# Exponentials of two blocks in one ScalarE instruction, in the first of two attention layers on eight cores

## The chip, the cores and the metric

One Trainium2 chip, a program on its 8 cores. Cores 2m and 2m+1 work on image m (of 4), each on one half of its positions; no core talks to another. The metric is the time on the device of the slowest core, in microseconds, lower is better. Names of engines: PE is TensorE (matmuls), DVE is VectorE, ACT is ScalarE, POOL is GpSimd, SP is the engine that starts the DMAs here.

## The reference

Two attention layers over x of shape (4, 256, 64, 64), so 4096 positions n of 256 channels per image. In the first, the softmax is taken over the whole 4096 x 4096 matrix of an image at once; in the second, over each row.

```python
# layer 0: 64 channels inside
energy = jnp.einsum('bcn,bcm->bnm', q, k)
att = jax.nn.softmax(energy.reshape(b, hw * hw), axis=-1).reshape(b, hw, hw)
out = jnp.einsum('bcm,bmn->bcn', v, att)
x = gamma[0] * (einsum('oc,bcn->bon', Wo, out) + bo) + x
...
# layer 1: 32 channels in q and k, 256 in v
attention = jax.nn.softmax(energy, axis=-1)
out = jnp.einsum('bcj,bij->bci', v, attention)
x = gamma[0] * out + x
```

## The kernel before

All products run in fp32r, and each operand is split into a rounded part (hi) and a remainder (lo), so a product is a sum of two or three.

**Layer 0.** A core computes all of its image's layer 0. The matrix of energies is cut into BLOCKS = 128 blocks of 128 rows twice over by 512 columns, kept as 128 x 1024: 8 chunks of 512 columns, in each U0 = 16 blocks. A block i goes through these steps, each on the engine named:

- energy0(i), PE, L556: 4 matmuls into one of three pairs of PSUM banks.
- evacuate0(i), DVE, L1153: the copy from PSUM into the block's place in the ring, and the maximum of each lane. After the last block of a chunk, L1158 reduces these to lane_max (16 numbers a lane to one), PE turns it over the lanes (turn_max, L566), and DVE takes the negated maximum of all (negate_max, L1163). Exponentials of a chunk can't start before that.
- exp0(i), ACT, L886: the exponential in place, with the maximum as bias and the sum of each lane as a second output; the sum takes a short instruction of its own (the reading of the accumulator).
- round0(i), L894 on ACT, L1209 on DVE or L1067 on POOL: the rounded part, to one of SLOTS = 4 places of phi. It waits until attend0(i - 4) is done.
- the remainder, block minus rounded part, to plo: on DVE (L1225) for odd i, on POOL (L1081) for even i, and on DVE for all once energies are over. POOL's waits for the one before it on DVE.
- attend0(i), PE, L575: 4 matmuls of the values with phi and plo.

In what follows the chunk's first block is 16m, and I write E(i), r(i), lo(i) and a(i) for exponential, rounding, remainder and attend0 of block i.

**What sets the order.** It is written out by hand: each engine has one loop over i from 0 to 127 (L629 for PE, L914 for ACT, L1060 for POOL, L1211 for DVE), and runs its instructions strictly in that order. The ring has RING = 21 places: two in the space of the values of layer 1, eight in xs (the input, which is loaded again later, L461), four in prob, six more of the values, one over the weights of layer 0. AHEAD = 19: at each even step i DVE evacuates blocks i + 19 and i + 20, PE computes energy0(i + 21) at step i ahead of attend0(i), ACT takes E(i + 1) and then r(i). Every eighth rounding (i % 8 == 7) is DVE's, the others ACT's; from LAST = 109 on they go in turn to ACT, POOL and DVE. At step 16m + 4 ACT also moves the result of the chunk before out of PSUM (L899).

**The end of layer 0.** Energies end at block 127. PE then has a(i) and seven projections project_out (L595, 4 matmuls each, WO_AT), four of whose results ACT moves to prob (L906). At step 111 POOL writes ones into two rows of ks (L1075), which layer 1 needs; the next rounding on POOL stands behind it. When all blocks are done, PE sums over the lanes and DVE makes the input of layer 1 (L1251).

**Layer 1** (from L661, L930, L1090 and L1273 on) isn't touched apart from what gives it its ones.

Of the kernel before, what the change touches and what calls it, by code (L numbers as in the profile page):

```python
# [24 lines left out]
F32 = mybir.dt.float32  # L25
# [26 lines left out]
IN_VALUES, IN_X, IN_PROB, IN_WEIGHTS = range(4)  # L52
# [22 lines left out]
ONES_AT = BLOCKS - AHEAD + 2  # L75
# [129 lines left out]
def build(nc, x, weights, wo0, percol, ident_d, out):  # L205
    ctx = ExitStack()
    with ctx:
        def sb(name, shape, dt):
            return ctx.enter_context(nc.sbuf_tensor(name, shape, dt))
# [35 lines left out]
        with nc.sbuf_tensor("ring_weights", [P, WIDE], F32) as ring_weights:  # L245
            pass
# [13 lines left out]
        ones = sb("ones", [P, 1], F32)  # L260
# [6 lines left out]
        sums = sb("sums", [P, BLOCKS], F32)  # L267
# [37 lines left out]
        def ring(i):  # L305

            kind, index = PLACES[i % RING]
            if kind == IN_VALUES:
                return ring_values[:, index, :]
            if kind == IN_X:  # L310
                return xs[:, index, :, :].rearrange("p k n -> p (k n)")
            return prob[:, index, :] if kind == IN_PROB else ring_weights[:, :]
# [137 lines left out]
        def _(sp):  # L450
# [8 lines left out]
            sp.dma_start(wo0s[:], wo0).then_inc(wo_loaded, 16)  # L459

# [33 lines left out]
        def _(pe):  # L494
# [134 lines left out]
            for i in range(BLOCKS):  # L629
                if i + AHEAD < BLOCKS and (i + AHEAD) % U0 == U0 - 1:  # L630
                    turn_max((i + AHEAD) // U0)
                if i + E_AHEAD < BLOCKS:
                    energy0(i + E_AHEAD)
                if i in WO_AT:
                    project_out(WO_AT[i])
                if i == BLOCKS - 1:

                    pe.wait_ge(lanes_sum, 1)
                    pe.wait_ge(s0_out, NC - 1)
                    mm(ps[:, 0, 0:1], ones[:, 0:1].to_broadcast([P, P]), lane_sum[:, 0:1],  # L640
                       start=True, stop=True).then_inc(sum_full, 1)
                attend0(i)
# [186 lines left out]
            pe.wait_ge(ones_set, 1)  # L829
# [5 lines left out]
        def _(act):  # L835
# [45 lines left out]
            def exp0(i):  # L881
                n, u = divmod(i, U0)
                if u == 0:

                    act.wait_ge(neg_set, n + 1)
                nc.scalar.activation(ring(i), ring(i), ACT.Exp, bias=neg_max[:, n:n + 1],  # L886
                                     accum_out=sums[:, i:i + 1]).then_inc(s0_exp, 1)

            def round0(i):
                act.wait_ge(s0_exp, i + 1)  # L890
# [19 lines left out]
            exp0(1)  # L910
# [110 lines left out]
        def _(pool):  # L1021
# [38 lines left out]
            for i in range(BLOCKS):  # L1060
                if hi_on(i) == ON_POOL:
                    pool.wait_ge(s0_exp, i + 1)
# [6 lines left out]
                if i == ONES_AT:  # L1069

                    pool.wait_ge(s0_energy, BLOCKS)
                    pool.wait_ge(*hi_done(max(j for j in range(i) if hi_on(j) == ON_POOL)))
                    pool.wait_ge(*lo_done(max(j for j in range(i) if lo_on_pool(j))))
                    settled(pool)
                    nc.gpsimd.memset(ks[K1:K1R, :].bitcast(F32), 1.0).then_inc(ones_set, 1)  # L1075
                    pool.wait_ge(ones_set, 1)
# [39 lines left out]
        def _(dve):  # L1116
# [88 lines left out]
            def round0(i):  # L1205
                dve.wait_ge(s0_exp, i + 1)
# [4 lines left out]
            for i in range(BLOCKS):  # L1211
# [15 lines left out]
                last = i - 1 + AHEAD  # L1227
# [251 lines left out]
```

## Time and profile before

| | us |
|---|---|
| median of 3 runs | 621.66 (621.44 to 621.87) |
| the profiled execution | 622.41 |
| its span, slowest of 8 cores (core 0) | 620.6 |
| spans of the 8 cores | 618.5 to 620.6 |
| PE busy, of the span | 582.1 (94%) |
| DVE busy | 500.0 (81%) |
| ACT busy | 487.2 (78%) |
| POOL busy | 270.4 (44%) |
| chain that ended last, by engine | PE 50%, ACT 30%, DVE 10%, waiting for nothing that shows 8% |

The shares are means over stages with different limits, so the stage must be looked at by itself. Layer 0's loop runs from 57 us to about 316 us of the span. In the rows of the timeline below the columns are: start in us, length in us, engine, line, operation, output<-input with their shapes; in brackets the time for which the engine was idle before it, and what ended that. Instructions on one engine overlap by about 0.1 us, so the step from one start to the next is a little shorter than the length printed. In the rows by stretch, each engine has its busy time in us and, in brackets, its instructions, in the order PE, PEld (weight loads), DVE, ACT, POOL; then the clock that TensorE was granted as a share of full speed, the busy share of the DMA engines, and GB/s. In the rows by line: count, then busy us and the mean ns of one, then idle us before them.

### The profile page before, as it was taken

The page shows a single profiled execution, that of the slowest core. Times are in us where ns is not written, and L with a number is a line of the kernel's source. Part 1 is how long each engine was busy: PE and PEld are TensorE (multiplying, and loading weights), DVE is VectorE, ACT ScalarE, POOL GpSimd, SP SyncE. Part 2 cuts the span into 40 slices and gives each one's busy share as a digit, 9 for nine tenths or more (in the row PEclk, how much of TensorE's full clock was granted, in tenths as well). Part 3 has the DMA queues.
Part 4 walks back from the last instruction along what each step waited for, and adds up shares of the span by engine and source line. Part 5 has one row for each costly group of instructions (what it writes and reads, how often), then busy time and mean ns, then how long its engine had stood idle before and what let it go on. Part 6 is the DMA issues. An engine that isn't in the chain of part 4 may idle for free.

```text
span 620.6 us, 7119 instructions; the slowest of 8 cores (618.5 to 620.6 us)
## 1 busy us (share of the span) xinstructions
PE 582.1 (94%) x2510; PEld 455.0 (73%) x2510; DVE 500.0 (81%) x629; ACT 487.2 (78%) x663; POOL 270.4 (44%) x124
## 2 busy tenths in 40 slices
PE   4998999999999999997998989899999999998996
PEld 3776777777777777765666878687788878886885
DVE  3798999999999999999889886867666778775334
ACT  4886999999999999998966545355788878885652
POOL 0862466656565666665225615655566610000000
PEclk9999999999999999997998999899999999999999
DMA  8200000000000000008100000000010001202000
GB/s 247 78 2 1 0 1 0 3 0 1 0 2 0 1 0 2 1 20 213 39 1 1 1 1 0 1 1 1 0 18 1 1 0 35 51 18 51 2 0 35
DMA packets 5364, 12.86 MB, mean 21 GB/s; under 512 B 1232, under 2 KB 1488, under 8 KB 5328
## 3 DMA queue, kind: packets, MB, share of 16 engines
q1 hardware_dynamic: 5328, 12.40, 7.6%
q8 instruction: 20, 0.33, 0.2%
q14 instruction: 16, 0.13, 0.1%
HBM read 10.29 MB, written 2.11 MB: 20 GB/s over the span
## 4 chain that ended last, share of the span: by engine, by line
PE 50%; ACT 30%; DVE 10%; issue 8%; DMA 1%; POOL 1%; SPq 0%; DVEq 0%; POOLq 0%
PE ps L743 27%; ACT phi L894 14%; ACT xs L886 6%; ACT ring_values L886 5%; PE ps L737 4%; PE ps L649 4%; PE ps L506 3%; PE ps L575 3%; ACT prob L886 3%; PE ps L556 2%; PE ps L595 2%; PE ps L702 2%; DVE plo L1349 2%; DVE xs L1251 1%; DVE first_neg L1257 1%
## 5 line engine op out<-in xcount | busy, mean ns | idle before, releaser
L575 PE MATMUL ps<-phi,v_low 128*128 128x512 f32 x256 | 108.6, 424 | 11.3 <-POOL plo L1081 7.3
L995 ACT ACTIVATE phi<-ps 128x1024 fp32r<-128x1024 f32 x64 | 65.6, 1025 | 65.8 <-PE ps L737 65.7
L1349 DVE TENSOR_TENSOR plo<-prob,phi 128x1024 fp32r<-128x1024 f32 x64 | 85.0, 1328 | 34.1 <-ACT prob L1002 34.1
L556 PE MATMUL ps<-ks,qs 128*128 128x512 f32 x256 | 102.6, 401 | 1.0 <-DVE v_low L1127 0.8
L575 PE MATMUL ps<-plo,v_low 128*128 128x512 f32 x256 | 102.0, 399 | 0.0
L556 PE MATMUL ps<-v_low,qs 128*128 128x512 f32 x256 | 101.2, 395 | 0.0
L1263 DVE TENSOR_REDUCE unit_neg<-ps 128x1 f32<-128x1024 f32 x48 | 58.7, 1223 | 47.6 <-PE ps L649 47.6
L1113 POOL TENSOR_TENSOR att<-att,prob 128x1024 f32<-128x1024 f32 x30 | 72.3, 2409 | 46.9 <-DVE plo L1349 46.9
L743 PE MATMUL ps<-phi,v_low 128*128 128x512 f32 x256 | 71.9, 406 | 3.7 <-DVE att L1411 1.9
L575 PEld LDWEIGHTS ps<-phi,v_low 128*128 128x128 f32 x256 | 49.0, 191 | 35.8 <-POOL plo L1081 17.9
L743 PE MATMUL ps<-phi,v_high 128*128 128x512 f32 x256 | 69.9, 396 | 0.0
L1081 POOL TENSOR_TENSOR plo<-xs,phi 128x1024 fp32r<-128x1024 f32 x21 | 50.6, 2410 | 43.5 <-DVE plo L1225 30.1
L1002 ACT ACTIVATE prob<-ps 128x1024 f32<-128x1024 f32 x64 | 65.3, 1021 | 0.0
L1153 DVE TENSOR_SCALAR_CACHE_REDUCE ring_values<-ps 128x1024 f32<-128x1024 f32 x50 | 60.5, 1220 | 5.1 <-PE ps L556 4.1
L1081 POOL TENSOR_TENSOR plo<-ring_values,phi 128x1024 fp32r<-128x1024 f32 x20 | 48.3, 2415 | 31.6 <-DVE plo L1225 17.7
L743 PEld LDWEIGHTS ps<-phi,v_low 128*128 128x128 f32 x256 | 49.4, 194 | 16.8 <-ACT phi L995 4.5
L1153 DVE TENSOR_SCALAR_CACHE_REDUCE xs<-ps 128x1024 f32<-128x1024 f32 x48 | 58.2, 1220 | 3.3 <-PE ps L556 2.5
L556 PEld LDWEIGHTS ps<-ks,qs 128*128 128x128 f32 x256 | 48.2, 188 | 14.6 <-DVE v_low L1127 1.7
L886 ACT ACTIVATE ring_values<-ring_values,neg_max 128x1024 f32<-128x1024 f32 x50 | 57.6, 1153 | 1.4 <-DVE neg_max L1163 1.4
L575 PEld LDWEIGHTS ps<-plo,v_low 128*128 128x128 f32 x256 | 49.1, 192 | 11.2 <-issue 1.7
L743 PEld LDWEIGHTS ps<-phi,v_high 128*128 128x128 f32 x256 | 48.0, 189 | 11.4
L556 PEld LDWEIGHTS ps<-v_low,qs 128*128 128x128 f32 x256 | 48.2, 188 | 10.6
(148 smaller groups left out, 1161.3 us busy)
## 6 DMA issues: line engine op xcount, KB each, us to landing
xs<-x_in SPq DMA_DIRECT2D x16, 512.0 KB, 6.2
y_out<-xs SPq DMA_DIRECT2D x8, 256.0 KB, 2.0
att<-z_dram SPq DMA_DIRECT2D x4, 256.0 KB, 5.9
att<-w_parts SPq DMA_DIRECT2D x1, 384.0 KB, 12.9
att<-w_parts SPq DMA_DIRECT2D x1, 256.0 KB, 5.4
wo0s<-w_o SPq DMA_DIRECT2D x1, 128.0 KB, 12.5
ident<-identity SPq DMA_DIRECT2D x1, 64.0 KB, 7.7
z_dram<-rzg SPq DMA_DIRECT2D x4, 2.0 KB, 2.5
```

What stands on the lines that cost most here:

```text
L556: last = mm(dst[:, j, :], qs[:, t * P:(t + 1) * P], k0[:, cols(n)], start=k0 is ks, stop=k0 is k0lo)
L575: last = mm(ps[:, n % 2, :], v0[:, 2 * u + j, :], part[:, i % SLOTS, j * BANK:(j + 1) * BANK], start=u == 0 and j == 0 and part is phi, st ...
L743: return mm(ps[:, 4 + k, :], v1(2 * u + j)[:, 0, lo, k * P:(k + 1) * P], part[:, u % SLOTS, j * BANK:(j + 1) * BANK], start=u == 0 and j = ...
L886: nc.scalar.activation(ring(i), ring(i), ACT.Exp, bias=neg_max[:, n:n + 1], accum_out=sums[:, i:i + 1]).then_inc(s0_exp, 1)
L894: nc.scalar.copy(phi[:, i % SLOTS, :], ring(i)).then_inc(hi_act, 1)
L995: nc.scalar.activation(phi[:, u % SLOTS, :].rearrange("p (k n) -> p k n", k=2), banks, ACT.Exp).then_inc(s1_hi, 1)
L1002: nc.scalar.activation(prob[:, u % SLOTS, :].rearrange("p (k n) -> p k n", k=2), banks, ACT.Exp).then_inc(s1_prob, 1)
L1081: nc.gpsimd.tensor_tensor(plo[:, i % SLOTS, :], ring(i), phi[:, i % SLOTS, :].bitcast(F32), ALU.subtract).then_inc(lo_pool, 1)
L1113: nc.gpsimd.tensor_tensor(zacc(n), zacc(n), prob[:, u % SLOTS, :], ALU.add).then_inc(s1_sum, 1)
L1153: nc.vector.tensor_scalar(ring(i).rearrange("p (j n) -> p j n", j=2), energy_banks(i), 1.0, None, ALU.mult, ALU.max, accum_out=rmax[:, i:i ...
L1263: nc.vector.tensor_reduce(unit_neg[:, g // GROUP % 2, i, w:w + 1], ps[:, bank:bank + 2, :].rearrange("p k n -> p (k n)"), AX.X, ALU.max, n ...
L1349: nc.vector.tensor_tensor(plo[:, u % SLOTS, :], prob[:, u % SLOTS, :], phi[:, u % SLOTS, :].bitcast(F32), ALU.subtract).then_inc(s1_lo, 1)
```

## The change

The exponentials of blocks i and i + 1 (i even) become one instruction over 128 x 2048, with one sum a lane for both. For that the places of both have to be neighbours, so the ring becomes 20 places in pairs (the place over the weights goes), AHEAD becomes 18 and energies run 20 blocks ahead. ACT takes the pair (i + 2, i + 3) at even step i ahead of r(i), but the first pair of a chunk only after the last rounding of the chunk before. Of 16 blocks DVE rounds one (i % 16 == 7) and ACT 15. turn_max moves behind energy0 in PE's step and belongs to the block after. LAST becomes 110. The ones come by a DMA out of a DVE-written tile of 128 x 64, started by SP after the last energy, in place of POOL's memset.

```diff
-PLACES = ([(IN_VALUES, 0), (IN_VALUES, 1)] + [(IN_X, n) for n in range(NC)] + [(IN_PROB, s) for s in range(SLOTS)]
-          + [(IN_VALUES, s) for s in range(2, VALUES_PLACES)] + [(IN_WEIGHTS, 0)])
+PLACES = ([(IN_VALUES, s) for s in range(VALUES_PLACES)] + [(IN_X, n) for n in range(NC)]
+          + [(IN_PROB, s) for s in range(SLOTS)])
...
-        return ON_DVE if i % 8 == 7 else ON_ACT
+        return ON_DVE if i % U0 == 7 else ON_ACT
...
-        ones = sb("ones", [P, 1], F32)
+        ones = sb("ones", [P, 2 * N // P], F32)
...
-        sums = sb("sums", [P, BLOCKS], F32)
+        sums = sb("sums", [P, BLOCKS // 2], F32)
...
+        def ring_pair(i):
+            kind, index = PLACES[i % RING]
+            if kind == IN_VALUES:
+                return ring_values[:, index:index + 2, :].rearrange("p s n -> p (s n)")
...
+        def exp_done(i):
+            return s0_exp, i // 2 + 1
...
+            sp.wait_ge(consts_set, 1)
+            sp.wait_ge(s0_energy, BLOCKS)
+            sp.dma_start(ks[K1:K1R, :].bitcast(F32), ones[:]).then_inc(ones_set, 16)
...
             for i in range(BLOCKS):
-                if i + AHEAD < BLOCKS and (i + AHEAD) % U0 == U0 - 1:
-                    turn_max((i + AHEAD) // U0)
                 if i + E_AHEAD < BLOCKS:
                     energy0(i + E_AHEAD)
+                if i + 1 + AHEAD < BLOCKS and (i + 1 + AHEAD) % U0 == U0 - 1:
+                    turn_max((i + 1 + AHEAD) // U0)
...
-                nc.scalar.activation(ring(i), ring(i), ACT.Exp, bias=neg_max[:, n:n + 1],
-                                     accum_out=sums[:, i:i + 1]).then_inc(s0_exp, 1)
+                nc.scalar.activation(ring_pair(i), ring_pair(i), ACT.Exp, bias=neg_max[:, n:n + 1],
+                                     accum_out=sums[:, i // 2:i // 2 + 1]).then_inc(s0_exp, 1)
...
             exp0(0)
-            exp0(1)
             copy_turned(NC - 1)
             act.wait_ge(w1_split, 1)
             for i in range(BLOCKS):
-                if 1 <= i < BLOCKS - 1:
-                    exp0(i + 1)
+                if i % 2 == 0 and (i + 2) % U0:
+                    exp0(i + 2)
                 if hi_on(i) == ON_ACT:
                     round0(i)
+                if i % U0 == U0 - 1 and i + 1 < BLOCKS:
+                    exp0(i + 1)
...
-                if i == ONES_AT:
-                    pool.wait_ge(s0_energy, BLOCKS)
...
-                    nc.gpsimd.memset(ks[K1:K1R, :].bitcast(F32), 1.0).then_inc(ones_set, 1)
...
-                last = i - 1 + AHEAD
+                last = i + AHEAD
                 if i % 2 and last < BLOCKS and last % U0 == U0 - 1:
                     negate_max(last // U0)
```

ACT, at the end of the first chunk. Before: r(13), E(15), r(14), then E(16) and E(17) in a row (15 is rounded by DVE), r(16), E(18).

```order
L894 CAST phi<-prob 128x1024
L886 ACTIVATE ring_values,sums<-ring_values,neg_max 128x1024
L894 CAST phi<-ring_values 128x1024
L886 ACTIVATE ring_values,sums<-ring_values,neg_max 128x1024 x2
L894 CAST phi<-ring_values 128x1024
L886 ACTIVATE ring_values,sums<-ring_values,neg_max 128x1024
```

After: the pair (14, 15), r(12) to r(15), the pairs (16, 17) and (18, 19), r(16) and r(17), the pair (20, 21).

```order
L901 ACTIVATE xs,sums<-xs,neg_max 128x2048
L909 CAST phi<-xs 128x1024 x4
L901 ACTIVATE prob,sums<-prob,neg_max 128x2048 x2
L909 CAST phi<-prob 128x1024 x2
L901 ACTIVATE ring_values,sums<-ring_values,neg_max 128x2048
```

Between r(13) and the first exponential of the next chunk two roundings stand now, where one exponential and one rounding stood; and two exponentials of blocks to come (one pair) more stand ahead of each even rounding.

DVE, the maximum of the second chunk. Before: the chunk's last evacuation (31), lane_max, the evacuation of 32, lo(13), negate_max.

```order
L1153 TENSOR_SCALAR prob,rmax<-ps 128x1024
L1158 TENSOR_REDUCE lane_max<-rmax 128x1
L1153 TENSOR_SCALAR prob,rmax<-ps 128x1024
L1225 TENSOR_TENSOR plo<-prob,phi 128x1024
L1163 TENSOR_REDUCE neg_max<-ps 128x1
L1153 TENSOR_SCALAR prob,rmax<-ps 128x1024 x2
```

After: the evacuations of 30 and 31, lane_max, lo(13), negate_max.

```order
L1159 TENSOR_SCALAR xs,rmax<-ps 128x1024 x2
L1164 TENSOR_REDUCE lane_max<-rmax 128x1
L1231 TENSOR_TENSOR plo<-xs,phi 128x1024
L1169 TENSOR_REDUCE neg_max<-ps 128x1
L1159 TENSOR_SCALAR xs,rmax<-ps 128x1024 x2
```

The chunk's last evacuation is now the second of its step, and the reduction to lane_max stands between it and lo(13).

## Rows read from the trace of the kernel before

**Rows 1.** Busy time by stretch: the loop, and the end of layer 0
```profile
100.00:150.00 50.00, 48.24 (x203) 37.23 (x203) 48.69 (x69) 50.00 (x75) 29.64 (x14) 1.00 0.00 1
285.00:290.00 5.00, 2.28 (x5) 1.82 (x6) 4.96 (x5) 2.64 (x7) 1.38 (x2) 0.64 0.53 163
```
**Rows 2.** Costliest groups by line: ScalarE in layer 0
```profile
L886 ACT ACTIVATE ring_values<-ring_values,neg_max 128x1024 f32<-128x1024 f32 x50 | 57.6, 1153 | 1.4 <-DVE neg_max L1163 1.4
L894 ACT CAST phi<-ring_values 128x1024 fp32r<-128x1024 f32 x40 | 41.7, 1041 | 0.0
L899 ACT COPY att<-ps 128x512 f32<-128x512 f32 x8 | 4.6, 577 | 4.3 <-PE ps L575 4.3
L906 ACT COPY prob<-ps 128x1024 f32<-128x1024 f32 x4 | 4.0, 1010 | 0.8 <-PE ps L595 0.7
```
**Rows 3.** Timeline of ScalarE: r(0); E(32), E(33), r(32), r(38); r(46), E(48)
```profile
60.55 1.05 ACT L894 CAST phi<-ring_values 128x1024 fp32r<-128x1024 f32 x1
...
121.58 1.15 ACT L886 ACTIVATE prob<-prob,neg_max 128x1024 f32<-128x1024 f32 x1
122.72 1.14 ACT L886 ACTIVATE prob<-prob,neg_max 128x1024 f32<-128x1024 f32 x1
123.86 1.04 ACT L894 CAST phi<-prob 128x1024 fp32r<-128x1024 f32 x1
...
136.82 1.04 ACT L894 CAST phi<-ring_values 128x1024 fp32r<-128x1024 f32 x1
...
152.53 1.04 ACT L894 CAST phi<-xs 128x1024 fp32r<-128x1024 f32 x1
153.47 1.16 ACT L886 ACTIVATE xs<-xs,neg_max 128x1024 f32<-128x1024 f32 x1
```
**Rows 4.** Timeline of VectorE: r(39); lo(41); lane_max, lo(45), negated maximum for E(48)
```profile
139.47 1.50 DVE L1209 CAST phi<-ring_values 128x1024 fp32r<-128x1024 f32 x1
...
144.43 1.39 DVE L1225 TENSOR_TENSOR plo<-ring_weights,phi 128x1024 fp32r<-128x1024 f32 x1
...
150.59 0.17 DVE L1158 TENSOR_REDUCE lane_max<-rmax 128x1 f32<-128x16 f32 x1
...
151.93 1.22 DVE L1225 TENSOR_TENSOR plo<-xs,phi 128x1024 fp32r<-128x1024 f32 x1
153.07 0.28 DVE L1163 TENSOR_REDUCE neg_max<-ps 128x1 f32<-128x128 f32 x1
```
**Rows 5.** Timeline of GpSimd: lo(38) and lo(40)
```profile
138.01 2.40 POOL L1081 TENSOR_TENSOR plo<-ring_values,phi 128x1024 fp32r<-128x1024 f32 x1 [2.23 <-ACT phi L894]
142.31 2.43 POOL L1081 TENSOR_TENSOR plo<-ring_values,phi 128x1024 fp32r<-128x1024 f32 x1 [1.89 <-DVE plo L1225]
```
**Rows 6.** Timeline of TensorE: first matmul of a(40), of the next energy, of a(43)
```profile
144.79 0.50 PE L575 MATMUL ps<-phi,v_low 128*128 128x512 f32 x1 [0.33 <-POOL plo L1081]
...
145.82 0.40 PE L556 MATMUL ps<-ks,qs 128*128 128x512 f32 x1
...
150.49 0.39 PE L575 MATMUL ps<-phi,v_low 128*128 128x512 f32 x1
```
**Rows 7.** Timeline, all engines, the end of layer 0: from E(112) on
```profile
280.82 1.15 ACT L886 ACTIVATE xs<-xs,neg_max 128x1024 f32<-128x1024 f32 x1 [0.62 <-DVE neg_max L1163]
...
281.64 3.51 POOL L1075 MEMSET ks<- 2x4096 f32 x1
...
282.67 3.03 DVE L1209 CAST phi<-xs 128x1024 fp32r<-128x1024 f32 x1
...
287.72 0.79 PE L575 MATMUL ps<-phi,v_low 128*128 128x512 f32 x1 [3.24 <-DVE plo L1225]
```
**Rows 8.** The chain that ended last, in order of time: a(111) to a(116)
```profile
287.72 6.50 PE ps L575 x16
...
296.88 1.72 PE ps L595 x4
298.59 1.63 PE ps L575 x7
```

More of the change, by code:

```diff
@@ L49 @@
 SLOTS = 4
-IN_VALUES, IN_X, IN_PROB, IN_WEIGHTS = range(4)
+IN_VALUES, IN_X, IN_PROB = range(3)
 VALUES_PLACES = 8
-PLACES = ([(IN_VALUES, 0), (IN_VALUES, 1)] + [(IN_X, n) for n in range(NC)] + [(IN_PROB, s) for s in range(SLOTS)]
-          + [(IN_VALUES, s) for s in range(2, VALUES_PLACES)] + [(IN_WEIGHTS, 0)])
+PLACES = ([(IN_VALUES, s) for s in range(VALUES_PLACES)] + [(IN_X, n) for n in range(NC)]
+          + [(IN_PROB, s) for s in range(SLOTS)])
 RING = len(PLACES)
@@ L74 @@
 FOLD_AT = 2 * P
-ONES_AT = BLOCKS - AHEAD + 2
 WO_AT = {BLOCKS - 18: 0, BLOCKS - 13: 3, BLOCKS - 12: 4, BLOCKS - 8: 5, BLOCKS - 6: 6, BLOCKS - 4: 1, BLOCKS - 2: 2}
@@ L242, in build @@
         w1raw = att[:, 2 * WIDE + W0:2 * WIDE + W0 + W1]
-        with nc.sbuf_tensor("ring_weights", [P, WIDE], F32) as ring_weights:
-            pass
         w0 = sb("w0", [P, 2, W0], F32R)
@@ L311, in ring @@
                 return xs[:, index, :, :].rearrange("p k n -> p (k n)")
-            return prob[:, index, :] if kind == IN_PROB else ring_weights[:, :]
+            return prob[:, index, :]
+        def ring_pair(i):
+            kind, index = PLACES[i % RING]
+            if kind == IN_VALUES:
+                return ring_values[:, index:index + 2, :].rearrange("p s n -> p (s n)")
+            if kind == IN_X:
+                return xs[:, index:index + 2, :, :].rearrange("p s k n -> p (s k n)")
+            return prob[:, index:index + 2, :].rearrange("p s n -> p (s n)")
         ps = ctx.enter_context(nc.psum_tensor("ps", [P, 8, BANK], F32))
@@ L760, in sum_over_keys @@
                 for q in range(TPC):
-                    last = mm(ps[:, bank, q:q + 1], zacc(n)[:, q * P:(q + 1) * P], ones[:], start=True, stop=True)
+                    last = mm(ps[:, bank, q:q + 1], zacc(n)[:, q * P:(q + 1) * P], ones[:, 0:1], start=True, stop=True)
                 last.then_inc(sum_keys, 1)
@@ L828, in _ @@
             pe.wait_ge(unit_free, UNITS)
-            pe.wait_ge(ones_set, 1)
+            pe.wait_ge(ones_set, 16)
             energies1(0, 0)
@@ L885, in exp0 @@
                     act.wait_ge(neg_set, n + 1)
-                nc.scalar.activation(ring(i), ring(i), ACT.Exp, bias=neg_max[:, n:n + 1],
-                                     accum_out=sums[:, i:i + 1]).then_inc(s0_exp, 1)
+                nc.scalar.activation(ring_pair(i), ring_pair(i), ACT.Exp, bias=neg_max[:, n:n + 1],
+                                     accum_out=sums[:, i // 2:i // 2 + 1]).then_inc(s0_exp, 1)
             def round0(i):
-                act.wait_ge(s0_exp, i + 1)
+                act.wait_ge(*exp_done(i))
                 if i >= SLOTS:
@@ L1061, in _ @@
                 if hi_on(i) == ON_POOL:
-                    pool.wait_ge(s0_exp, i + 1)
+                    pool.wait_ge(*exp_done(i))
                     if i >= SLOTS:
@@ L1068, in _ @@
                                             ALU.mult, ALU.add).then_inc(hi_pool, 1)
-                if i == ONES_AT:
-                    pool.wait_ge(s0_energy, BLOCKS)
-                    pool.wait_ge(*hi_done(max(j for j in range(i) if hi_on(j) == ON_POOL)))
-                    pool.wait_ge(*lo_done(max(j for j in range(i) if lo_on_pool(j))))
-                    settled(pool)
-                    nc.gpsimd.memset(ks[K1:K1R, :].bitcast(F32), 1.0).then_inc(ones_set, 1)
-                    pool.wait_ge(ones_set, 1)
                 if lo_on_pool(i):
@@ L1148, in evacuate0 @@
                     dve.wait_ge(*xlo0_done(index))
-                elif kind == IN_WEIGHTS:
-                    dve.wait_ge(p0_v, NC)
                 dve.wait_ge(s0_energy, i + 1)
@@ L1166, in sum_exponentials @@
             def sum_exponentials():
-                dve.wait_ge(s0_exp, BLOCKS)
-                nc.vector.tensor_reduce(chunk_sums[:], sums[:].rearrange("p (n u) -> p n u", u=U0), AX.X,
+                dve.wait_ge(*exp_done(BLOCKS - 1))
+                nc.vector.tensor_reduce(chunk_sums[:], sums[:].rearrange("p (n u) -> p n u", u=U0 // 2), AX.X,
                                         ALU.add).then_inc(lanes_sum_a, 1)
@@ L1205, in round0 @@
             def round0(i):
-                dve.wait_ge(s0_exp, i + 1)
+                dve.wait_ge(*exp_done(i))
                 if i >= SLOTS:
```

## The prediction

> **What bounds the kernel now.** The shares of the whole span mislead (PE 94%), so I read layer 0's loop by stretches first. From 100 to 150 us ScalarE is busy 50.00 of 50 us, VectorE 48.69 and TensorE 48.24 [rows 1]: ScalarE has no gap and sets the pace. Its own timeline gives the price of each piece as the step from one start to the next: an exponential with its sum 1.14 us (121.58 to 122.72), a rounding 0.94 (152.53 to 153.47) [rows 3], the copy of 512 columns 0.48 (0.58 long [rows 2], less the overlap of 0.10 that the other pieces show). A chunk of 16 blocks is 16 x 1.14 + 14 x 0.94 + 0.48 = 31.88, and E(32) to E(48) is 31.89 [rows 3]. So the loop is ScalarE's work and nothing else.
>
> The second thing to read is how near the next limit is. E(48) needs the negated maximum of its chunk, which starts at 153.07 and takes 0.28 [rows 4], so it is there at 153.35; E(48) starts at 153.47 [rows 3]. The margin is 0.12 us, in each chunk. And E(112) did wait 0.62 for it [rows 7]. A change that makes ScalarE faster meets this chain at once, so I follow it back. r(38) at 136.82 [rows 3] -> POOL's lo(38), 138.01 to 140.41 [rows 5] -> DVE's r(39), which starts at 139.47 but ends only at 140.97, 0.56 after POOL's end [rows 4] -> lo(39) -> POOL's lo(40), 142.31 to 144.74 [rows 5] -> a(40) at 144.79 [rows 6]: 7.97 us from r(38). From there TensorE runs without a stop, five groups of four matmuls in 150.49 - 145.82 = 4.67, so 0.934 a group (the first after a wait 1.03) [rows 6]. The energy ahead of a(43) is evacuated from about 150.78 on, lo(45) starts at 151.93, the negated maximum at 153.07 [rows 4]. With its 0.28 and 0.04 for the signal, an exponential could start 8.60 after a(40). The chain r(38) to E(48) takes 7.97 + 8.60 = 16.57, ScalarE's own work in that stretch 16.65.
>
> **The change part by part.**
>
> *The pair.* No row shows 2048 columns. From 512 to 1024 columns a copy grows from 577 to 1010 ns [rows 2], 0.433 for 512; 1024 more would be 0.87, and the pair 1.14 + 0.87 = 2.00. The bounds: 2.28 if nothing is saved, and 1.88, two roundings, if both sums became free; I take 2.00, since it comes from rows of the same engine. The Trainium skill (ScalarE: Activation LUTs, What ACT_TABLE_LOAD costs) gives about 1990 ns for such an instruction of 2048 columns with a bias per lane; less the overlap that would be 1.98, and the sum 0.1 us a chunk lower.
>
> *ScalarE's work in a chunk:* 8 x 2.00 + 15 x 0.94 + 0.48 = 30.58 against 31.88. If nothing else mattered, 1.3 us less a chunk. TensorE's own 32 groups of 0.934 are 29.9, so it wouldn't forbid that.
>
> *What is moved on ScalarE.* The pair (i + 2, i + 3) stands ahead of r(i). From the first exponential of a chunk to the rounding 16m + 6 it was 8 exponentials, 6 roundings and the copy, 15.24 (121.58 to 136.82 [rows 3]); now it is five pairs (the fifth is that of 8 and 9), 6 roundings and the copy: 10.00 + 5.64 + 0.48 = 16.12. So r(6) comes 0.88 later after the chunk's start than before, though the engine does less in all.
>
> *What is moved on DVE.* From r(6) to a(8) the links are the same, with r(7) still on DVE: 7.97. From a(8) on: energies run 20 ahead, so the energy of the chunk's last block is at step 11, three groups of energy after a(8), as before the energy of the block that followed it. Its evacuation is the second of DVE's step 12. The reduction to lane_max (0.17 [rows 4], some 0.12 more until the evacuation's result may be read), which was covered by one more evacuation, now stands between it and lo(13), and negate_max behind that. So 8.60 + 0.29 = 8.89. TensorE's turn_max hides under lo(13), 1.14.
>
> *The sum of a chunk:* 16.12 + 7.97 + 8.89 = 32.98, against 31.89. ScalarE's 30.58 no longer counts: it would wait about 2.4 us at each chunk's first pair (a part of it in front of the roundings 14 and 15, whose places come free late). The wait goes from the engine to the chain, and the chain is 1.09 longer than what is removed.
>
> *The start.* r(0) stands at 60.55 [rows 3] and now has one more pair ahead of it: 62.55. r(6) is then 3 pairs and 6 roundings on, 62.55 + 6.00 + 5.64 = 74.19, and E(16) 16.86 later, 91.05. Before it was 121.58 - 31.89 = 89.69: 1.4 late. Six more chunks: E(112) at 91.05 + 6 x 32.98 = 288.9, before 280.82 [rows 7]. That is 8.1 late.
>
> *The end of layer 0.* Here the memset goes. It lies on POOL from 281.64 to 285.15, and DVE's rounding cast begins at 282.67 and takes 3.03, to 285.70, 0.55 after the memset's end [rows 7]; the loop's r(39) ended 0.56 after POOL's [rows 4, 5]. So that cast can't run beside a POOL instruction. The Trainium skill (SBUF — State Buffer, Who interferes with whom) has it that a cast in a 2-port mode takes a pair of ports shared with GpSimd, and that whichever comes second waits for the whole instruction of the other; the trace agrees with its 0.56 and 0.55. Through the cast TensorE stands still 3.24 us [rows 7], the stretch from 285 on has 2.28 of 5 us of matmuls, and the granted clock is 0.64 there [rows 1], part of the time the lower level of 1.2 GHz: 16 matmuls of a(111) to a(114) take 6.50 where four groups at full clock are 3.74 [rows 8]. From E(112) to a(116) it was 298.59 - 280.82 = 17.77.
> After: E(112) 288.9, two pairs to 292.9, r(113) on ScalarE to 294.0, lo(113) 1.26 to 295.2, a(113) and a(114) 1.87, a projection 1.72 (296.88 to 298.59 [rows 8]), a(115), another projection: a(116) at 301.4 to 301.5. So 12.6 from E(112), and the end gives back 5.2 of the 8.1. From a(116) on TensorE works without a stop in both (11 attends, 4 projections), and ScalarE's pairs and moves keep ahead of it. POOL's rounding 111 can hold lo(109) back by some 0.4; that is in the range.
>
> *The DMA of the ones* waits for the last energy; SP's next instruction, the reload of xs, waits for a remainder at about the same time, and the ones are needed 80 us later. Nothing. Wider ones and fewer sums: nothing, DVE waits for weights at its start. The ring of 20 keeps its distance of two between a place's last reader and its next evacuation. Nothing.
>
> **The sum.** Layer 0 ends 2.9 us later: 622.41 + 2.9 = 625.3 for a profiled execution, and 621.66 + 2.9 = 624.6 against the median (the profiled one lies 0.75 above it).
>
> **The rivals.**
>
> *A. The chain doesn't form and it is faster.* Should the maxima be there in time, a chunk takes ScalarE's 30.58. r(6) at 74.19, 8 roundings more than r(6) itself and 3 pairs to E(16): 88.7; E(112) at 272.1, 8.7 early, and with the end's 5.2 some 608. For it: ScalarE is busy to 50.00 of 50. Against it: the margin of 0.12 us. It need not come whole: the change is neutral if a chunk takes 32.5, 0.5 less than I sum, since 1.4 + 6 x 0.61 = 5.1 is what the end gives back. A pair at 1.88 takes 0.6 off each chunk and would do it: 619 to 621.
>
> *B. The shared ports lengthen the chain.* lo(41) on DVE took 1.39 where 1.22 is usual, and ended 1.08 after POOL's lo(40) (144.74) [rows 4, 5]. By my order POOL's lo(12) ends 0.3 before DVE wants lo(13). If POOL is later than that by 0.5, lo(13), and with it the maximum, slips by as much: 0.3 to 0.6 a chunk, 626.5 to 628.5. The Trainium skill's same section says that a DVE instruction with two SBUF inputs contends with a GpSimd one that reads SBUF, which is this case.
>
> *C. The end gives nothing back.* POOL's own roundings take the port in the memset's place, or TensorE falls to the lower level again (0.64 before [rows 1]) because ScalarE is late: then 3 to 5 of the 5.2 stay lost, 627.5 to 629.5.
>
> **How the numbers follow.** My forecast, 622.5 to 626.5, has 0.5. A whole has 0.08 and its half-way form, 614 to 621, 0.2; B 0.12, C 0.1. Likeliest 624.6. For 8 in 10 the range leaves out A whole and the end of C: 616 to 629. A measurement tells about 0.2% from no change, 1.2 us. Faster by more (below 620.4): 0.08 and most of 0.2, 0.25. Within: the low edge of the forecast and the top of the half-way form, 0.2. Slower: 0.55.
>
> **What would show it.** Right: ScalarE idles about 1 us or more at each chunk's first pair, released by the negated maximum; chunks of 33.0; pairs 2.00 apart from the next start; r(6) 16.1 after the chunk's first pair; at the end no cast above 1.5 us on DVE, and full clock on TensorE. Wrong: ScalarE without gaps in the loop (A), lo(13) longer than 1.3 us ahead of the maximum (B), TensorE idle or at the lower level after E(112) (C). The weakest terms are the pair's price, which counts five times a chunk, and the order of DVE and POOL around lo(13), which no row shows.

## The result: 5 us slower, and the profile after

The changed kernel takes 627.63 us (median of 4, 626.80 to 628.09), the kernel before 621.76 in the same comparison. The ratio is 1.0081, 95% interval 1.0068 to 1.0094: slower by 0.8%. The two medians differ by 5.9 us, the ratio stands for 5.0, and the comparisons below, whose kernel before took 622.4 to 622.7, also give 5.0. The profiled execution took 628.09 with a span of 626.3 on its slowest core. Some executions show a lower granted clock on one or both dies and take 633 to 668 us, and the medians of the experiments leave these out.

| span of the cores, us | before | after |
|---|---|---|
| slowest | 620.6 (core 0) | 626.3 (core 1) |
| median of cores 0 to 3 | 619.2 | 624.5 |
| median of cores 4 to 7 | 620.0 | 622.9 |

The page of the kernel after, first its busy times, then the pair of exponentials among the costliest groups:

```profile
PE 584.0 (93%) x2510; PEld 455.1 (73%) x2510; DVE 503.8 (80%) x623; ACT 476.7 (76%) x541; POOL 265.0 (42%) x123
...
PE 64%; DVE 22%; issue 7%; POOL 3%; ACT 2%; DMA 1%; SPq 0%; DVEq 0%; ACTq 0%
...
L901 ACT ACTIVATE ring_values<-ring_values,neg_max 128x2048 f32<-128x2048 f32 x28 | 56.2, 2009 | 3.2 <-DVE neg_max L1169 3.2
```

ScalarE did get what it was meant to: 476.7 us busy instead of 487.2. But it went from 30% of the chain that ended last to 2%, and DVE from 10% to 22%. The share of 2% is too low to be read by itself: this chain goes back by what released each instruction last, and the test with two instructions in the place of the pair shows that ScalarE's first five pairs of a chunk still decide its length.

Busy time by stretch, the counterpart of [rows 1] in the loop (stretch, PE, PEld, DVE, ACT, POOL, clock, DMA share, GB/s):

```profile
100.00:150.00 50.00, 47.61 (x198) 35.98 (x198) 48.84 (x66) 48.06 (x51) 29.27 (x13) 1.00 0.00 1
150.00:200.00 50.00, 47.27 (x201) 36.39 (x201) 48.50 (x67) 46.16 (x49) 29.35 (x13) 1.00 0.00 1
```

ScalarE had 50.00 of 50 before; now it has gaps, and TensorE is busy less than its 48.24 of before. Where the gaps are, ScalarE's timeline over the second chunk shows (start, length, line, in brackets the wait before it and its releaser), the counterpart of [rows 3]:

```profile
74.08 1.03 ACT L909 CAST phi<-ring_values 128x1024 fp32r<-128x1024 f32 x1
...
91.64 2.01 ACT L901 ACTIVATE prob<-prob,neg_max 128x2048 f32<-128x2048 f32 x1 [0.86 <-DVE neg_max L1169]
93.64 2.00 ACT L901 ACTIVATE prob<-prob,neg_max 128x2048 f32<-128x2048 f32 x1
95.63 1.98 ACT L909 CAST phi<-prob 128x1024 fp32r<-128x1024 f32 x2
...
107.76 1.04 ACT L909 CAST phi<-ring_values 128x1024 fp32r<-128x1024 f32 x1
...
120.70 1.05 ACT L909 CAST phi<-xs 128x1024 fp32r<-128x1024 f32 x1 [0.25 <-PE ps L590]
122.56 1.05 ACT L909 CAST phi<-xs 128x1024 fp32r<-128x1024 f32 x1 [0.81 <-PE ps L590]
124.48 2.01 ACT L901 ACTIVATE xs<-xs,neg_max 128x2048 f32<-128x2048 f32 x1 [0.88 <-DVE neg_max L1169]
```

These are r(6), the first pairs of the chunk at 91.64, r(22), r(30), r(31), and the first pair of the next chunk. A pair steps 2.00 to the next start. From 91.64 to r(22) it is 16.12, from there to 124.48 another 16.72, so a chunk takes 32.84, where it took 31.89. ScalarE waits three times at the end of a chunk: 0.25 and 0.81 before its last two roundings, for an attend to free a place, and 0.88 for the maximum, 1.94 together.

The links between r(22) and that wait, from the timelines of POOL, DVE and TensorE: lo(22), r(23) on DVE, lo(24), a(24).

```profile
108.94 2.41 POOL L1090 TENSOR_TENSOR plo<-ring_values,phi 128x1024 fp32r<-128x1024 f32 x1 [1.95 <-ACT phi L909]
110.47 1.43 DVE L1215 CAST phi<-ring_values 128x1024 fp32r<-128x1024 f32 x1
113.24 2.41 POOL L1090 TENSOR_TENSOR plo<-ring_values,phi 128x1024 fp32r<-128x1024 f32 x1 [1.89 <-DVE plo L1231]
115.70 0.50 PE L590 MATMUL ps<-phi,v_low 128*128 128x512 f32 x1 [0.32 <-POOL plo L1090]
```

From r(22) to a(24) it is 7.94 us (107.76 to 115.70), from there to the next chunk's first pair 8.78. Behind a(24) TensorE works without a stop up to the energy of the chunk's last block.

The other end of that wait, DVE's timeline at the same chunk's end, the counterpart of [rows 4]:

```profile
121.68 1.23 DVE L1159 TENSOR_SCALAR_CACHE_REDUCE ring_values<-ps 128x1024 f32<-128x1024 f32 x1 [0.21 <-PE ps L571]
122.95 0.17 DVE L1164 TENSOR_REDUCE lane_max<-rmax 128x1 f32<-128x16 f32 x1
123.03 1.22 DVE L1231 TENSOR_TENSOR plo<-xs,phi 128x1024 fp32r<-128x1024 f32 x1
124.17 0.28 DVE L1169 TENSOR_REDUCE neg_max<-ps 128x1 f32<-128x128 f32 x1
```

The last evacuation waits for TensorE's energy, and lane_max, lo(29) and the negated maximum follow with gaps under 0.1 us, up to 0.03 us before the pair starts.

The end of layer 0, the counterpart of [rows 7]: from the timelines of ScalarE (the first row), DVE (the next four) and POOL (the last two):

```profile
289.32 2.00 ACT L901 ACTIVATE xs<-xs,neg_max 128x2048 f32<-128x2048 f32 x1 [3.36 <-DVE neg_max L1169]
...
287.23 1.86 DVE L1231 TENSOR_TENSOR plo<-xs,phi 128x1024 fp32r<-128x1024 f32 x1
...
291.55 0.68 DVE L1215 CAST phi<-xs 128x1024 fp32r<-128x1024 f32 x1
...
297.52 1.95 DVE L1231 TENSOR_TENSOR plo<-xs,phi 128x1024 fp32r<-128x1024 f32 x1
...
321.19 2.48 DVE L1257 SCALAR_TENSOR_TENSOR xs<-ps,gscale,xs 128x1024 f32<-128x1024 f32 x2
...
286.97 1.04 POOL L1084 TENSOR_SCALAR phi<-xs 128x1024 fp32r<-128x1024 f32 x1
...
297.18 1.22 POOL L1084 TENSOR_SCALAR phi<-prob 128x1024 fp32r<-128x1024 f32 x1 [2.50 <-PE ps L590]
```

E(112) comes at 289.32, 8.5 later than before. The cast that took 3.03 takes 0.68, and the input of layer 1 begins at 321.19, where the kernel before had it at 316.39 on its slowest core: 4.8 of the 8.5 are still there. Each kernel is read on its own slowest core here. In the mean of the eight cores E(112) comes 7.8 later (280.56 and 288.40), and from E(112) to the reciprocal ahead of layer 1's input it is 34.4 before (34.1 to 35.0) and 31.3 after, on every core: 3.1 given back, 4.7 still there. The remainders of 109 and 115 take 1.86 and 1.95 instead of 1.22; POOL rounds at the same time (286.97 and 297.18).

### The profile page after: what moved, and what is told of

Its sections match the earlier page's. It is cut to its first block, busy times and chain, and to the rows that moved or that the text cites. A ratio compares the mean times of both kernels' runs of the same rounds, so it can differ in the third digit from the quotient of the medians.

```text
span 626.3 us, 6988 instructions; the slowest of 8 cores (621.0 to 626.3 us)
## 1 busy us (share of the span) xinstructions
PE 584.0 (93%) x2510; PEld 455.1 (73%) x2510; DVE 503.8 (80%) x623; ACT 476.7 (76%) x541; POOL 265.0 (42%) x123
## 4 chain that ended last, share of the span: by engine, by line
PE 64%; DVE 22%; issue 7%; POOL 3%; ACT 2%; DMA 1%; SPq 0%; DVEq 0%; ACTq 0%
PE ps L758 27%; PE ps L571 10%; PE ps L590 10%; PE ps L752 4%; DVE plo L1231 4%; PE ps L664 4%; DVE ring_values L1159 3%; DVE xs L1159 3%; PE ps L521 3%; POOL plo L1090 3%; PE ps L717 2%; DVE prob L1159 2%; PE ps L610 2%; DVE plo L1355 2%; DVE phi L1215 1%
## 5 line engine op out<-in xcount | busy, mean ns | idle before, releaser
L1090 POOL TENSOR_TENSOR plo<-ring_values,phi 128x1024 fp32r<-128x1024 f32 x23 | 55.5, 2411 | 50.7 <-ACT phi L909 32.5
L1159 DVE TENSOR_SCALAR_CACHE_REDUCE ring_values<-ps 128x1024 f32<-128x1024 f32 x56 | 68.0, 1220 | 7.4 <-PE ps L571 6.3
L901 ACT ACTIVATE ring_values<-ring_values,neg_max 128x2048 f32<-128x2048 f32 x28 | 56.2, 2009 | 3.2 <-DVE neg_max L1169 3.2
```

The source lines that it names most:

```text
L901: nc.scalar.activation(ring_pair(i), ring_pair(i), ACT.Exp, bias=neg_max[:, n:n + 1], accum_out=sums[:, i // 2:i // 2 + 1]).then_inc(s0_ex ...
L1090: nc.gpsimd.tensor_tensor(plo[:, i % SLOTS, :], ring(i), phi[:, i % SLOTS, :].bitcast(F32), ALU.subtract).then_inc(lo_pool, 1)
L1159: nc.vector.tensor_scalar(ring(i).rearrange("p (j n) -> p j n", j=2), energy_banks(i), 1.0, None, ALU.mult, ALU.max, accum_out=rmax[:, i:i ...
```

## The experiments

All ratios are to the kernel before the change, with their 95% intervals; the times of before in the comparisons are 622.4 to 622.7. Edits are against the changed kernel where nothing else is said.

### The rounding ahead of the pair

```diff
-                if i % 2 == 0 and (i + 2) % U0:
-                    exp0(i + 2)
                 if hi_on(i) == ON_ACT:
                     round0(i)
+                if i % 2 == 0 and (i + 2) % U0:
+                    exp0(i + 2)
```

> The changed kernel, with the rounding of an even block ahead of the pair of exponentials instead of behind it; nothing else. Theory (the chain): from a chunk's first pair to the rounding 16m + 6 there are four pairs instead of five, so 14.1 us instead of 16.1, and with the 16.7 us measured from there to the next chunk's first pair a chunk takes 30.8 instead of 32.8; with r(0) to r(6) 2.0 earlier as well, E(112) comes 14 us earlier, at 275, and the kernel takes about 614, 1.2% less than before the change. ScalarE stays close to without gaps, since its own work is 30.6 a chunk. Rival (ScalarE's own work, or the width of the instruction, is what made the change slow): the order of two instructions on it changes nothing in the sum of its work, so the time stays within 1 us of 627.6. Second rival (DVE or POOL takes over as the bound, with DVE busy 48.8 of 50 us in the changed kernel): a part only, 618 to 624.

Measured: 616.53 us, ratio 0.9902 (0.9888 to 0.9915), 11.1 less than the changed kernel. ScalarE's timeline there, two chunks' first pairs:

```profile
89.24 2.01 ACT L901 ACTIVATE prob<-prob,neg_max 128x2048 f32<-128x2048 f32 x1 [0.25 <-DVE neg_max L1169]
91.36 1.05 ACT L909 CAST phi<-prob 128x1024 fp32r<-128x1024 f32 x1
...
104.45 2.01 ACT L901 ACTIVATE ring_values<-ring_values,neg_max 128x2048 f32<-128x2048 f32 x1
106.58 1.05 ACT L909 CAST phi<-ring_values 128x1024 fp32r<-128x1024 f32 x1
...
120.47 2.01 ACT L901 ACTIVATE xs<-xs,neg_max 128x2048 f32<-128x2048 f32 x1 [0.24 <-DVE neg_max L1169]
```

A chunk takes 31.23 (89.24 to 120.47), 1.6 less than in the changed kernel. It is not the 2.0 I expected: r(16) now follows the pair that makes its own input, and stands 2.12 after it instead of 2.00 (as r(24) does in the row at 106.58 behind its pair of 104.45, 2.13), and ScalarE's own work, 30.58, is close. It still waits 0.24 for the maximum. By the links, the first pair to r(22) is about 14.26 where 14.1 was expected, and from r(22) to the next chunk 16.97 where the changed kernel has 16.72. The theory of the chain had the direction and most of the size; that the sum of ScalarE's work or the width of the instruction had made the change slow falls, since neither is altered here.

### Two instructions again in the place of the pair

```diff
-                nc.scalar.activation(ring_pair(i), ring_pair(i), ACT.Exp, bias=neg_max[:, n:n + 1],
-                                     accum_out=sums[:, i // 2:i // 2 + 1]).then_inc(s0_exp, 1)
+                for j in (i, i + 1):
+                    nc.scalar.activation(ring(j), ring(j), ACT.Exp, bias=neg_max[:, n:n + 1],
+                                         accum_out=sums[:, j:j + 1]).then_inc(s0_exp, 1)
```

> The changed kernel, with each pair again as two instructions of 1024 columns with a sum each, in the same place in the order; nothing else. Theory (the chain has five pairs a chunk in it): each pair costs 2.28 instead of 2.00, so a chunk is 5 x 0.28 = 1.4 longer, 34.2; the first chunk 4 x 0.28 = 1.1; E(112) 9.5 later than in the changed kernel, and the end of layer 0 keeps at most 1 more: 637 to 638.5. Rival (ScalarE waits at each chunk's first pair for the maximum anyway, 2.4 us a chunk, so its own speed is worth nothing): the added 8 x 0.28 = 2.2 a chunk go into that wait, 627 to 629.

Measured: 636.87 us, ratio 1.0227 (1.0213 to 1.0241), 9.2 more than the changed kernel and 0.1 below the range expected. The first exponentials of two chunks:

```profile
91.91 1.16 ACT L902 ACTIVATE prob<-prob,neg_max 128x1024 f32<-128x1024 f32 x1 [0.86 <-DVE neg_max L1170]
...
126.16 1.16 ACT L902 ACTIVATE xs<-xs,neg_max 128x1024 f32<-128x1024 f32 x1 [0.87 <-DVE neg_max L1170]
```

A chunk takes 34.25, which is 1.41 more, five times 0.28 and not eight times, while the wait for the maximum stays at 0.86. So the pair itself is worth 9 us in this order, although ScalarE waits at each chunk's end, and all the rest of the change together costs 14 against the kernel before. A wait doesn't make an engine's speed worthless: five of the eight pairs lie between the wait and the rounding from which the chain to the next maximum starts.

### POOL's memset back in the changed kernel

```diff
-            sp.dma_start(ks[K1:K1R, :].bitcast(F32), ones[:]).then_inc(ones_set, 16)
...
+                if i == ONES_AT:
+                    nc.gpsimd.memset(ks[K1:K1R, :].bitcast(F32), 1.0).then_inc(ones_set, 1)
```

> The changed kernel, with the ones written by POOL's memset again (behind its rounding 111) instead of by the DMA; nothing else. Theory (what the memset cost in the kernel before was that it met DVE's rounding cast at a time when TensorE had work): here E(112) is late, DVE casts its next block at 291.55, and a memset from about 288.1 to 291.6 is over by then; 627.6, +0 to +1. Rival (the price is the memset's own, wherever it stands, and its removal gave 4 to 5 us): 631 to 633.

Measured: 627.63 us, ratio 1.0080 (1.0067 to 1.0092), the same as the changed kernel. From its timelines of POOL and DVE on core 3, its slowest:

```profile
287.93 3.51 POOL L1090 MEMSET ks<- 2x4096 f32 x1
...
291.31 0.68 DVE L1221 CAST phi<-xs 128x1024 fp32r<-128x1024 f32 x1
```

The memset is over at 291.44. The cast, which lasts 0.68, wasn't held up noticeably. From E(112) to the reciprocal it is 31.3 us on every core, as without the memset. The DMA of the ones therefore earns nothing in the changed kernel.

### The DMA of the ones in the kernel before

The same edit the other way round, on the kernel before the change.

> The kernel before the change, with the ones by DMA and no memset on POOL; nothing else, so the part of the change at the end of layer 0 alone. Theory: DVE's cast of 3.03 us goes back to 0.7 to 1.2, TensorE's stop of 3.24 us shrinks to about 1, and it doesn't fall to the lower clock level for the 16 matmuls behind it: 4 to 5 us less than before, 617 to 618. Rival (TensorE would have waited at the same place for ScalarE's E(112) to E(115), of which the first waits 0.62 us for the maximum): 1 to 2.5 us less, 619.3 to 620.7.

Measured: 619.74 us, ratio 0.9956 (0.9942 to 0.9969), 2.7 less than before. This is a miss: the size lies in the rival's range, though the waits left are for DVE's remainders and not for ScalarE. DVE's timeline and TensorE's, on core 3, its slowest:

```profile
281.85 0.69 DVE L1205 CAST phi<-xs 128x1024 fp32r<-128x1024 f32 x1
```
```profile
283.86 0.50 PE L579 MATMUL ps<-phi,v_low 128*128 128x512 f32 x1 [0.18 <-DVE plo L1221]
285.84 0.50 PE L579 MATMUL ps<-phi,v_low 128*128 128x512 f32 x1 [0.78 <-DVE plo L1221]
289.56 0.51 PE L579 MATMUL ps<-phi,v_low 128*128 128x512 f32 x1 [1.39 <-DVE plo L1221]
```

The cast takes 0.69 instead of 3.03 and the lower clock doesn't come (1.00 granted on every core from 276 to 296 us), but in the place of TensorE's stop of 3.24 [rows 7] stand several smaller ones, 2.35 in all, for remainders on DVE. From E(112) to the reciprocal ahead of layer 1's input it is 32.4 us on every core (281.03 to 313.39 on core 1), before 34.3 on core 1 (281.01 to 315.29).

The lower clock is hardly what the memset costs. In the profile of the kernel before, cores 4, 6 and 7 were granted the full clock from 276 to 296 us, cores 1, 2, 3 and 5 in the mean 0.91 of it, and core 0 0.83. From E(112) to the reciprocal the first three took 34.6, the next four 34.1 to 34.3, core 0 35.0. Where the clock stayed full, TensorE waited for DVE a second time, as on core 4:

```profile
287.64 0.50 PE L575 MATMUL ps<-phi,v_low 128*128 128x512 f32 x1 [3.24 <-DVE plo L1225]
...
292.50 0.50 PE L575 MATMUL ps<-phi,v_low 128*128 128x512 f32 x1 [1.39 <-DVE plo L1225]
```

On the other cores the slower matmuls filled that wait. On these three cores, where the clock plays no part, the memset's removal gives 2.2 us.

This is the only part of the change that was run alone on the kernel before, and there it is a gain.

### The negated maximum ahead of the remainder

```diff
+                last = i + AHEAD
+                if i % 2 and last < BLOCKS and last % U0 == U0 - 1:
+                    negate_max(last // U0)
                 if not lo_on_pool(i):
...
-                if i % 2 and last < BLOCKS and last % U0 == U0 - 1:
-                    negate_max(last // U0)
```

> The changed kernel, with DVE's negated maximum of the next chunk ahead of the remainder lo(16m + 13) instead of behind it; nothing else. Theory (the last link of the chain is DVE's order, 1.14 us of lo and then 0.28): in the changed kernel lane_max is ready at 123.12, the lanes are turned 0.6 later, so the negated maximum is there at about 124.05 instead of 124.45 and each chunk's first pair 0.4 earlier: 0.4 x 7 = 2.8, about 624.8. Rival (the remainder, which now comes 0.9 us later, holds TensorE instead, with its attend due 1.9 us after the turn): 627 to 629.

Measured: 623.95 us (9 executions), ratio 1.0024 (1.0012 to 1.0035), 3.5 less than the changed kernel by the ratios, where 2.8 was expected. ScalarE's first pairs there:

```profile
91.28 2.02 ACT L901 ACTIVATE prob<-prob,neg_max 128x2048 f32<-128x2048 f32 x1 [0.40 <-DVE neg_max L1169]
...
123.66 2.01 ACT L901 ACTIVATE xs<-xs,neg_max 128x2048 f32<-128x2048 f32 x1 [0.40 <-DVE neg_max L1169]
```

The wait for the maximum goes from 0.88 to 0.40 and a chunk from 32.84 to 32.38. DVE's order at this point was the last link. Two effects that the 2.8 left out work against each other: the wait before E(112) falls by 1.1, from 3.36 to 2.26, but from E(112) to the reciprocal it is 32.4 instead of 31.3 on every core.

### DVE rounds two of 16 blocks

```diff
-        return ON_DVE if i % U0 == 7 else ON_ACT
+        return ON_DVE if i % 8 == 7 else ON_ACT
```

> The changed kernel, with DVE rounding two of 16 blocks again (every eighth) and ScalarE 14; nothing else. Theory (the rounding given to ScalarE isn't what made the loop longer, since from the fifth pair on the chain passes it by): ScalarE has 0.94 less work a chunk and waits as much more for the maximum; DVE's second cast and its remainder fall beside the two pairs at the head of a chunk; 627 to 628.5, the last if DVE's cast is late for the chain. Rival (the 15th rounding is what costs): 0.94 x 7 = 6.6 less, 621.

Measured: 627.11 us, ratio 1.0075 (1.0062 to 1.0088), 0.5 less than the changed kernel, with overlapping intervals. ScalarE's waits at the first pairs:

```profile
90.40 2.01 ACT L901 ACTIVATE prob<-prob,neg_max 128x2048 f32<-128x2048 f32 x1 [2.71 <-DVE neg_max L1169]
...
123.23 2.01 ACT L901 ACTIVATE xs<-xs,neg_max 128x2048 f32<-128x2048 f32 x1 [2.72 <-DVE neg_max L1169]
```

A chunk is 32.83, as with 15 roundings; the rounding that ScalarE no longer does (0.94) is found again in its waits, which are 2.95 a chunk instead of 1.94. The extra rounding, the part of the change that gives ScalarE work, cost nothing. Nor is DVE's sum of work the bound, since it does one cast more a chunk here.

### The order of the roundings at the end

On the kernel with the rounding first:

```diff
+    if i == LAST + 1:
+        return ON_ACT
     return (ON_ACT, ON_POOL, ON_DVE)[(i - LAST) % 3]
```

> The kernel with the rounding first (the changed kernel, r(i) ahead of the pair), and the rounding of block 111 on ScalarE instead of POOL; nothing else. Theory (POOL's rounding of 111 runs from 274.98 to 276.03 and holds DVE's lo(109), 1.88 us instead of 1.22, and so the last chunk's maximum): lo(109) 1.22, E(112) 0.66 earlier, where ScalarE waits 1.85 us anyway; 0.6 to 0.7 less than the 616.5 of the kernel with the rounding first: 615.9. Rival (TensorE's attends and projections set the end): 616.5 +-0.3.

Measured: 615.55 us (3 executions), ratio 0.9890 (0.9875 to 0.9905). By the ratios it is 0.7 less than the kernel with the rounding first, as expected, but the two intervals overlap. The trace says it more clearly: ScalarE's wait before E(112) falls from 1.85 to 0.21, of which the rounding itself fills 0.94.

```profile
277.61 2.01 ACT L903 ACTIVATE xs<-xs,neg_max 128x2048 f32<-128x2048 f32 x1 [0.21 <-DVE neg_max L1171]
```

### The three reorderings together

> The changed kernel with three reorderings: r(i) ahead of the pair, the negated maximum ahead of lo(16m + 13), the rounding of 111 on ScalarE. Theory (what is left of ScalarE's wait for the maximum, 0.25 a chunk in the kernel with the rounding first, goes, and a chunk comes near ScalarE's own 30.6 plus the 0.2 to 0.4 that its first roundings wait for the sum of the first pair): 0.25 x 7 + 0.65 less than 616.5, 614 to 614.5. Rival (the remainder, delayed, holds TensorE): 616 to 617.

Measured: 614.57 us (3 executions), ratio 0.9871 (0.9856 to 0.9886). This version beats both kernels, by 8 us the one before and by 13 the changed one. Its busy times by stretch:

```profile
100.00:150.00 50.00, 49.30 (x211) 38.75 (x209) 47.61 (x70) 49.91 (x53) 31.39 (x13) 1.00 0.00 1
```

ScalarE is without gaps again, as in [rows 1], with less work a chunk, and TensorE at 49.30.

### ScalarE's moves one step later at the end

```diff
-WO_MOVE_AT = {BLOCKS - 10: 3, BLOCKS - 8: 4, BLOCKS - 6: 5, BLOCKS - 4: 6}
+WO_MOVE_AT = {BLOCKS - 9: 3, BLOCKS - 8: 4, BLOCKS - 6: 5, BLOCKS - 3: 6}
```

On the changed kernel:

> The changed kernel, with ScalarE's first and last moves of projected results (L921) one step later, behind the roundings 119 and 125 instead of ahead of them; nothing else. Theory (at the end of layer 0 TensorE waits 0.49 us before a(119), since r(119) stands behind a pair and a move, and its remainder then runs into POOL's rounding of 120 and takes 1.91 us): r(119) 0.9 earlier, lo(119) 1.22 long, no wait at a(119): 0.5 to 0.9 less, 626.7 to 627.1. Rival (the move itself is needed by the projection at step 120): 627.6 or more.

Measured: 627.46 us (4 executions), ratio 1.0083 (1.0070 to 1.0097): nothing. On core 1, with a span of 622.7, TensorE and POOL at the place:

```profile
308.71 0.50 PE L590 MATMUL ps<-phi,v_low 128*128 128x512 f32 x1 [0.81 <-DVE plo L1231]
```
```profile
302.65 2.04 POOL L1084 TENSOR_SCALAR phi<-ring_values 128x1024 fp32r<-128x1024 f32 x1 [5.21 <-PE ps L590]
```

The wait before a(119) is gone, and one of 0.81 stands before a later attend: r(119) came earlier, DVE's remainder got the port first, and now POOL's rounding of 120 takes 2.04 where it had taken 1.05. From E(112) to the reciprocal it is 31.5 us on every core instead of 31.3, so the edit lost a little. The two take turns, and the one that comes second pays. My theory for this edit falls, though not for the reason that the rival gave. The same edit on the three reorderings:

> The kernel with the three reorderings, and the first and last move one step later. Theory: 0.3 to 0.9 less than the 614.6 of the three alone, 613.7 to 614.3. Rival: 614.6 +-0.3.

Measured: 614.63 us, ratio 0.9876 (0.9861 to 0.9891), the same as without it: the rival's number, and not the theory's.

## Why the prediction was right, and where it was too small

The way and the mechanism were right, the size was not: 2.9 us more were forecast and 5 to 6 measured. 627.63 lies above the forecast's own 622.5 to 626.5 and within the wider 616 to 629.

- **The bound.** That ScalarE's own work set the pace with a margin of 0.12 us before the maxima, and that this chain would take over, is what the profile after shows: waits of 0.86 to 0.88 for the negated maximum at the first pair of the chunks shown. The two-rounding test shows that ScalarE's sum is off the path, the test with the maximum ahead of lo that the chain's end is on it, and the tests with the rounding first and with two instructions that ScalarE's first five pairs are in it.
- **The pair:** 2.00 forecast, 2.00 measured (91.64 to 93.64). The Trainium skill's figure (ScalarE: Activation LUTs, What ACT_TABLE_LOAD costs), some 1990 ns for 2048 columns, agrees with the 2009 of the group. The 1.98 worked out from it takes off only the 0.01 by which an exponential's step of 1.14 is below its 1153 ns, and not the 0.10 by which instructions overlap.
- **The chunk:** first pair to the rounding 16m + 6, 16.12 forecast and 16.12 measured; from there to the next chunk 16.86 forecast (7.97 and 8.89), 16.72 measured (7.94 and 8.78); together 32.98 against 32.84. The wait was foreseen in its sum, 2.4 us, and measured as 1.94, a part of it in front of the last two roundings.
- **The start:** r(6) at 74.19 forecast, 74.08 measured; E(16) at 91.05, measured 91.64, 0.6 later: the first chunk took 17.56 from r(6), 0.84 more than the second. It did so on cores 1 and 5 only (17.46 on core 5); on the other six it took 16.71 to 16.74. On core 1 POOL's lo(6) was released by DVE's lo(5) and began 1.90 after r(6), where lo(22) began 1.18 after r(22), released by that rounding; so 0.7 of the 0.84 is DVE being late once, at the start, on two cores.
- **E(112):** 288.9 forecast, 289.32 measured on core 1. By then the sum was 0.4 short. The last chunk took 33.48 (255.84 to 289.32), 0.6 more than the others, as POOL's rounding of 111 held lo(109), 1.86 instead of 1.22. That had been put at "some 0.4" and left to the range; it belonged into the sum.
- **The step that failed is the end of layer 0.** It was to give back 5.2 of the 8.1. On the slowest cores, from E(112) to layer 1's input the forecast had 30.4 (319.3 less 288.9), measured are 31.9 (289.32 to 321.19): 3.7 given back, 1.5 short (3.1 given back in the mean of the cores). Some 0.6 of it is lost up to a(116): the first matmul of a(116) is 17.2 after E(112) before and 12.6 after, 4.6 given back. The forecast had the 12.6, but took it from 17.77, which is a(116)'s place in the chain [rows 8], 0.56 later than in the timeline. From there on 0.9 more is lost, 18.4 to layer 1's input before and 19.3 after. TensorE before, TensorE after (two rows), and DVE's lo(119):

```profile
298.03 0.80 PE L575 MATMUL ps<-phi,v_low 128*128 128x512 f32 x1
...
301.92 0.80 PE L590 MATMUL ps<-phi,v_low 128*128 128x512 f32 x1
...
305.77 0.50 PE L590 MATMUL ps<-phi,v_low 128*128 128x512 f32 x1 [0.49 <-DVE plo L1231]
...
303.81 1.91 DVE L1231 TENSOR_TENSOR plo<-prob,phi 128x1024 fp32r<-128x1024 f32 x1 [0.21 <-ACT phi L909]
```

"From a(116) on TensorE works without a stop in both, and ScalarE's pairs and moves keep ahead of it" is wrong: TensorE waits 0.49 us before a(119), and lo(115) and lo(119), held by POOL's roundings of 117 and 120, take 1.95 and 1.91. I had costed every remainder at its price alone, 1.14 to 1.26, although [rows 4] has one of 1.39 beside POOL. The edit with the moves shows that this isn't one late instruction: it comes back elsewhere. I had also taken the memset's removal for the cause of the gain. In the changed kernel it isn't (627.63 with and without it): the collision was gone because E(112) came so late that DVE's cast met at most the memset's last 0.13 us (from 291.31 to 291.44). In the kernel before it is worth 2.7 us, and the lower clock, which the forecast also counted as a cost there, accounts for 0.4 of them at most (35.0 on core 0 against 34.6 on cores at full clock).
- **The rest:** 2.9 forecast, plus 1.5, plus 0.4, makes the 4.8 us by which layer 1's input is later. The span is 5.7 longer; 0.9 of that is layer 1, which no edit touches, 305.1 us on core 1 against 304.2 on core 0 before. Over the eight cores layer 1 takes 302.1 to 305.1 after, but only 303.8 to 304.4 before. The kernel before with the ones by DMA has 302.1 to 305.2, so the wider spread doesn't come from the pairs; what makes it, and so whether these 0.9 belong to the change, stays open.
- **The rivals.** A, the chain that doesn't form, did not come. It becomes real by an order that I hadn't thought of, the rounding ahead of the pair. B, the remainder lo(16m + 13) held by POOL, did not come in the loop (1.22 at 123.03); it came in the last chunk and at the end. In the loop another remainder pays: lo(17) takes 2.60 on core 1 (from 97.67) and ends 1.08 after POOL's lo(16), and so does its like in each later chunk; it costs nothing, since ScalarE has no gap from the first pair to r(22). The Trainium skill (SBUF — State Buffer, Who interferes with whom) has a DVE instruction with two SBUF inputs contend with a GpSimd one that reads SBUF: the traces agree, with 1.86 to 1.95 for such remainders beside POOL's roundings, up to 2.62 beside POOL's own remainders, and 1.22 where neither is in the way. C was put too coarsely: TensorE kept full clock, and what was lost was 1.5, not 3 to 5. Of the change's further parts, the ring of 20 and the later turn_max were not run alone.

## What to carry to other kernels

An engine without gaps is not the only thing that sets the pace; before making it faster, take the next chain behind it, link by link, and compare its length with the engine's work over the same stretch. Here they were 0.12 us apart. Batching two units into one instruction doubles how far the engine looks ahead, and in a fixed order that look-ahead delays what stands behind it: where the batched instruction goes is worth more here (11 us) than what batching saves (9 us in the worse order; in the better one it wasn't measured). And a cost that a change removes should be asked for in the new timing, not in the old one: the memset was free once the cast came later.

## What the runs showed of the hardware

A cast of 128 x 1024 on DVE, 0.68 us alone, took 3.03 beside a memset on POOL that only writes, and ended 0.55 after it. In the other direction POOL's rounding, 1.05 alone, took 2.04 when a DVE remainder with two SBUF inputs was ahead of it. Both engines pay, in these cases the one that starts second.

On ScalarE an exponential with a sum over 1024 columns steps 1.14 us to the next start, over 2048 columns 2.00. The saving is 0.28 a pair in the changed kernel; an instruction that reads the pair's own result right behind it starts 2.12 to 2.13 after it, and not 2.00.
